# SiLU of the gate written to a tile in SBUF instead of back into its PSUM bank

## What was changed

ACT writes the SiLU to a new SBUF tile `SZ` (128 x 4 x 128, one copy, 2 KB a partition) instead of into the PSUM bank, and the four DVE instructions of `nrm` read it from there. `sz` waits for the `nrm` of the quarter before. The statistics tile of the start, `p.st`, now lies over `SZ` instead of over `QE`.

```diff
@@ nrm (DVE)
         dv.wait_ge(s["SZ"], n + 1)
         dv.wait_ge(s["on"], 12 * n + 12)
         for u in range(4):
-            ins = v.scalar_tensor_tensor(co[:, u, :], co[:, u, :], m.ty[:, u:u + 1], bk.out[:, u * 128:(u + 1) * 128], ALU.mult, ALU.mult)
+            ins = v.scalar_tensor_tensor(co[:, u, :], co[:, u, :], m.ty[:, u:u + 1], m.SZ[:, u, :], ALU.mult, ALU.mult)
         ins.then_inc(s["nrm"], 1)
@@ sz (ACT)
         n = 4 * w + q
         ac.wait_ge(s["z"], n + 1)
-        a.activation(bk.out[:], bk.out[:], ACT.Silu).then_inc(s["SZ"], 1)
+        ac.wait_ge(s["nrm"], n)
+        a.activation(m.SZ[:], by(bk.out[:], 4), ACT.Silu).then_inc(s["SZ"], 1)
@@ program
             m.JS = alloc(lp, "JS", [128, 4, 128])
+            m.SZ = alloc(lp, "SZ", [128, 4, 128])
             m.NTr = alloc(lp, "NTr", [128, 4, 128])
...
-            p.st = m.QE[:].rearrange("p r d -> p (r d)")[:, 0:6 * NT].rearrange("p (n k) -> p n k", k=6)
+            p.st = m.SZ[:].rearrange("p u d -> p (u d)")[:, 0:6 * NT].rearrange("p (n k) -> p n k", k=6)
```

## The program it belongs to

```python
core = ...                                   # (B, S, 32 heads, 128), from the chunked recurrence
zr = z.reshape(Bs, Ss, NV, DV)               # z = x @ W_z
var = jnp.mean(core * core, axis=-1, keepdims=True)
normed = core * jax.lax.rsqrt(var + EPS) * norm_w * jax.nn.silu(zr)
return jnp.einsum('bsv,hv->bsh', normed.reshape(Bs, Ss, VAL_DIM), W_out)
```

## Baseline

| | |
|---|---|
| time, median of 3 | 4560.97 us (4559.32 to 4561.58) |
| profiled execution | 4561.58 us, span 4559.5 us |
| PE busy | 4340.6 us (95%) |
| PEld busy | 3241.7 us (71%) |
| DVE busy | 3701.2 us (81%) |
| ACT busy | 2842.3 us (62%) |
| POOL busy | 2697.6 us (59%) |
| mean granted TensorE clock | 0.982 |

### Profiler output for the unedited kernel

How to read it: one execution, slowest core, us unless ns; L and a number is a source line. 1 busy time by engine, 2 the same in 40 slices (tenths; PEclk the granted TensorE clock), 3 DMA queues, 4 the chain that set the end, 5 groups by cost and what they waited for, 6 DMA issues and landing times. The chain is left out here.

```text
span 4559.5 us, 93746 instructions
## 1 busy us (share of the span) xinstructions
PE 4340.6 (95%) x31188; PEld 3241.7 (71%) x31188; DVE 3701.2 (81%) x8326; ACT 2842.3 (62%) x5356; POOL 2697.6 (59%) x8592
## 2 busy tenths in 40 slices
PE   4799999999999999999999999999999999998798
PEld 2477777777777777777777777777777777776444
DVE  6688888888888888888888888888888888885554
ACT  3467666666666776666666666666666667664111
POOL 1566666666666666666666666666666666664000
PEclk7799999999999999999999999999999999999999
DMA  3122122222122221222121222222221222210200
GB/s 107 39 48 48 41 44 43 47 48 46 39 55 44 50 47 37 48 52 51 40 54 43 48 48 41 44 52 47 49 51 43 45 45 50 43 40 20 70 14 19
DMA packets 575835, 209.75 MB, mean 46 GB/s; under 512 B 455180, under 2 KB 539660, under 8 KB 574328
## 3 DMA queue, kind: packets, MB, share of 16 engines
q1 hardware_dynamic: 574392, 200.48, 19.8%
q0 software_dynamic: 960, 3.28, 0.3%
HBM read 155.84 MB, written 47.81 MB: 45 GB/s over the span
## 5 line engine op out<-in xcount | busy, mean ns | idle before, releaser
L740 DVE SCALAR_TENSOR_TENSOR CV<-pp,CW,CV 128x1023 f32<-128x1023 f32 (+2 forms) x768 | 981.2, 1278 | 42.8 <-ACT CV L1122 26.5
L343 PE MATMUL pp<-A,W 128*128 128x512 f32 x2048 | 970.2, 602 | 11.9 <-DVE CV L740 9.3
L1413 POOL TENSOR_TENSOR UL<-UL,TM 128x126 f32<-128x126 f32 (+22 forms) x1984 | 737.8, 372 | 155.4
L1410 POOL TENSOR_TENSOR TM<-UL,XL 128x126 f32<-128x126 f32 (+22 forms) x1984 | 708.5, 357 | 151.1 <-issue 16.4
L343 PEld LDWEIGHTS pp<-A,W 128*128 128x128 f32 x2048 | 375.5, 194 | 313.7 <-issue 297.1
L1210 ACT ACTIVATE QE<-qa,TAB 128x128 f32<-128x128 f32 x1024 | 319.6, 364 | 428.1 <-PE qa L482 427.9
L863 DVE SCALAR_TENSOR_TENSOR St<-St,TAB,kv 128x128 f32<-128x128 f32 x1024 | 308.8, 343 | 312.2 <-PE kv L501 304.5
L1221 ACT ACTIVATE VS<-qa,EB 128x128 f32<-128x128 f32 x1024 | 320.4, 365 | 284.2 <-PE qa L492 278.9
L524 PE MATMUL emit<-Wz,A 128*128 128x256 f32 x2048 | 485.4, 380 | 4.3 <-DVE A L914 4.1
L545 PE MATMUL emit<-Wo,NTr 128*128 128x256 f32 x2048 | 487.3, 381 | 1.1 <-ACT NTr L1254 1.1
L1122 ACT ACTIVATE CV<-pp,CW 128x1024 f32<-128x1024 f32 x256 | 285.5, 1115 | 274.2 <-PE pp L343 274.2
(11 more groups left out here) (232 smaller groups left out, 9465.7 us busy)
## 6 DMA issues: line engine op xcount, KB each, us to landing
W<-wqkv SPq DMA_DIRECT2D x256, 128.0 KB, 3.7
XL<-xb SPq DMA_DIRECT2D x128, 256.0 KB, 4.0
UL<-c_u SPq DMA_DIRECT2D x64, 256.0 KB, 2.9
xb<-X SPq DMA_DIRECT2D x512, 32.0 KB, 1.7
Wz<-wz SPq DMA_DIRECT2D x64, 256.0 KB, 2.8
ub<-UL SPq DMA_DIRECT2D x128, 128.0 KB, 2.9
N<-ub SPq DMA_DIRECT2D x256, 64.0 KB, 2.2
Wo<-wo SPq DMA_DIRECT2D x64, 256.0 KB, 3.8
```

The source lines that it names most:

```text
L343: ins = t.matmul(bk.pp[:, 512 * h:512 * h + 512], m.W[:, c, k, :], m.xnT[:, w // KH % 2, c, 512 * h:512 * h + 512], start=c == 0, stop=c == 1)
L740: v.scalar_tensor_tensor(m.CV[:, t, d:S], bk.pp[:, 0:S - d], m.CW[:, w % KH, t, 3 - d:4 - d], m.CV[:, t, d:S], ALU.mult, ALU.add).then_inc ...
L1410: gp.tensor_tensor(m.TM[:, 0:a, 0:b], m.UL[:, 0:a, k:k + 1].to_broadcast([128, a, b]), m.XL[:, k, k + 1:32].unsqueeze(1).to_broadcast([128 ...
L1413: gp.tensor_tensor(m.UL[:, 0:a, k + 1:32], m.UL[:, 0:a, k + 1:32], m.TM[:, 0:a, 0:b], ALU.subtract).then_inc(s["sub"], 1)
```

## On the chip

Run time went up by 1.1%.

The changed kernel takes 4612.91 us (median of 4, 4608.61 to 4615.93) against 4560.15 us; the ratio is 1.0113, 95% interval [1.0099, 1.0128]. It is slower by about 53 us.

What follows compares the result with a forecast made beforehand. The prediction took TensorE to set the loop's pace, busy 1180 of 1200 us. Of 126 us added VectorE time, a quarter, about 30 us, was to reach TensorE: 4590 us, between 4556 and 4660.

Steps and rivals of the forecast that it cites:

- Direction and mechanism: In the loop, multiplies reading two SBUF tensors contend with GpSimd working in SBUF; 4590 us, slower with chance 0.58.
- The added VectorE time: The 1024 multiplies (342 ns) meet a 372 ns GpSimd instruction with chance 0.66, losing about half of it: 126 us.
- The share that reaches TensorE: VectorE's idle time takes most added time; a quarter, about 30 us, reaches TensorE through the state and decay steps.
- ScalarE's 11 ns: ScalarE's SiLU goes from 586 to about 598 ns, 256 x 12 ns = 3 us, off the path.
- The rival of shorter SBUF reads: No contention; multiplies some 60 ns shorter free 61 us of VectorE time, a quarter giving 4546 us; chance of faster 0.14.

## Looking back

### Why the forecast of a slower kernel held, and where its sum was off

**The main cause.** VectorE's four multiplies of quarter 1 now read two SBUF tensors while GpSimd runs a 1.9 us multiply of V in SBUF, and the first of them is held until it ends: the four take 1.82 us instead of 1.11 us, once in each of 64 units, at a place where TensorE was already waiting (0.20 us, then 0.91 us). With only that quarter reading SBUF the kernel took 4603.87 us, 45 us over the kernel before; with only that quarter back in PSUM it took 4563.41 us; and with GpSimd's multiply of V moved by one step, all reads still from SBUF, 4563.42 us. The changed kernel takes 4612.91 us against 4560.15 us.

**Direction and mechanism: right.** The prediction forecast 4590 us, slower, because the multiplies would be the first two-SBUF-tensor instructions of VectorE in the loop beside a busy GpSimd. With ScalarE's new destination and wait alone, the kernel took 4561.9 us, no difference clear of noise. The Trainium skill, page "SBUF — State Buffer", section "Who interferes with whom", says that such a VectorE instruction contends with GpSimd instructions that read SBUF, and calls the pair of ports that the two share an exclusive lock. The traces agree for a multiply that starts behind a GpSimd instruction: one lasted up to 1886 ns beside an instruction of 1893 ns, and the mask subtraction with one operand in PSUM kept its 0.69 us beside the same instruction. That the sharing is a port is the page's reading; the runs show the waiting.

**The added VectorE time: right in size, for partly wrong reasons.** The prediction came to 126 us, by letting each multiply meet a GpSimd instruction of 372 ns with a chance of 0.66 and lose half of it; measured were 134.6 us. That the two lie so close is partly luck, as there is no average meeting. The fixed order places it: quarter 2 meets only short Newton steps and grows by 0.02 us, quarter 3 by 0.6 us, quarter 0 by 0.7 to 0.9 us (both from the elimination's instructions; with those left out they took 1.13 and 1.14 us), quarter 1 by 0.7 us. The prediction did not look at which instruction runs beside which quarter; the 1.9 us multiply of V beside quarter 1 decided.

**The share that reaches TensorE: the step that failed.** The prediction let one fourth of VectorE's added time through to TensorE, about 30 us, by way of the state and decay steps; the kernel lost 53 us, and by another way. No uniform share exists. Quarter 1's 45 us passed in full, since TensorE stood waiting for that result: its weight loads waited 69.1 us for the multiplies, 20.9 us before. The 88 us that the multiplies of the other three quarters gained were taken almost wholly from VectorE's own wait for TensorE, which fell from 304.5 to 222.0 us with those three in SBUF, and cost under 0.17% by the interval. The two parts, each measured by itself, add to about 45 + 5 = 50 us, near the 53 us of both together; 3 us are within the noise of these runs. The trace of the kernel before already held the sign: TensorE's weight loads waited 20.9 us in 67 waits for these multiplies, about one a unit, while VectorE was 2.3 us early before the transpose of quarter 0 and 2.7 us early before that of quarter 3. The prediction looked for the sensitive place at the decay matrices, whose wait of 114 us did not move.

**ScalarE's 11 ns: right.** The prediction said 586 to 598 ns, off the path; measured were 597 ns and no change of the time.

**The rival of shorter SBUF reads: wrong.** A multiply that met nothing took 339 ns from SBUF (median with only quarter 1 in SBUF) and 340 ns from PSUM. The 60 ns less for each multiply, from which the prediction's rival came to 4546 us, did not show.

### What to carry to other kernels

When an operand of VectorE moves from PSUM to SBUF, see on the timeline which GpSimd instruction runs beside it, in each place where it recurs: in this kernel the price was the rest of that instruction, so a long one is the danger more than GpSimd's busy share. Then ask at each place whether TensorE is already waiting for the result or takes it at once; there the price passes in full, elsewhere idle time takes it. The cure can be one step of order: put the long GpSimd instruction where GpSimd waits anyway and VectorE works with PSUM or single operands that don't collide.

### What the runs showed of the hardware that was not expected

The loser was mostly VectorE: with the multiplies in SBUF, GpSimd's elimination instructions averaged 370 ns against 372 before and the multiply of V 1893 against 1895 ns, while VectorE's multiplies grew from 342 to 469 ns. But GpSimd paid too, once a unit. In quarter 2 one of its small Newton steps begins 0.10 us after the first multiply, and takes 0.31 instead of 0.20 us (changed kernel):

```profile
1576.73 1.13 DVE L900 SCALAR_TENSOR_TENSOR CO<-CO,ty,SZ 128x128 f32<-128x128 f32 x4
...
1576.83 0.31 POOL L1396 TENSOR_SCALAR tk<-tk 128x8 f32<-128x8 f32 x1
```

```profile
L1396 POOL TENSOR_SCALAR tk<-tk x192: 192/201/306, 73.2 to 4144.2; 128x8 f32<-128x8 f32 x192
```

In the changed kernel 62 of these 192 steps take 0.3 us; with ScalarE's destination changed but the multiplies reading PSUM, none of them takes more than 202 ns. The `tensor_tensor` that begins beside a later multiply of the same quarter kept its 0.20 us (1577.21 us), so not every GpSimd instruction behind a multiply is held, and which ones are stays open.

A VectorE instruction with a single SBUF input can be held too: with the elimination left out, the `max` on a 128x16 tile in SBUF lasted 970 ns (median) instead of 175 ns beside the multiply of V, and TensorE's waits behind it rose by 49 us, while the kernel took 4597 us. The Trainium skill, page "SBUF — State Buffer", section "Who interferes with whom", counts `tensor_scalar` among the operations that can enter a mode with two ports; that this small instruction was in one is inferred from that page, and the trace shows only the wait. The kernel before already had such waits, though small: the first guess of the reciprocal root, a `tensor_scalar` on a 128x4 tile, has a median of 170 ns and a longest of 366 ns:

```profile
L890 DVE TENSOR_SCALAR ty<-tv x256: 158/170/366, 206.6 to 4219.0; 128x4 int32<-128x4 int32 x128
```

In quarter 3, where it begins behind a GpSimd instruction of 0.75 us and ends just after it, it takes 0.28 us:

```profile
1640.45 0.75 POOL L1471 TENSOR_TENSOR wd<-wd,wv 128x268 f32<-128x268 f32 x1
1640.95 0.28 DVE L890 TENSOR_SCALAR ty<-tv 128x4 int32<-128x4 int32 x1
```
